# A graph transformer on one core: keys and queries computed with features on partitions, and scores summed over features by TensorE

### What is the reference?

```python
def _transformer_conv(x, src, dst, edge_attr, Wq, bq, Wk, bk, Wv, bv, We, Ws, bs):
    q = x @ Wq + bq
    k = x @ Wk + bk
    v = x @ Wv + bv
    e = edge_attr @ We
    kj = k[src] + e
    alpha = jnp.sum(q[dst] * kj, axis=-1) / jnp.sqrt(jnp.float32(D))
    amax = jax.ops.segment_max(alpha, dst, num_segments=N)
    p = jnp.exp(alpha - amax[dst])
    denom = jax.ops.segment_sum(p, dst, num_segments=N)
    w = p / denom[dst]
    msg = (v[src] + e) * w[:, None]
    agg = jax.ops.segment_sum(msg, dst, num_segments=N)
    return agg + x @ Ws + bs
...
for i in range(L):                      # L = 3, D = 64
    x = _transformer_conv(x, src, dst, edge_attr, Wq[i], ...)
    x = jax.nn.relu(x)
    if i < L - 1:
        x = _layer_norm(x, ln_gamma[i], ln_beta[i])
return jax.nn.log_softmax(x, axis=1)
...
# second part: 4 heads of 16 features, no bias, no edge features
q = (x @ Wq).reshape(N, H, Dh)
k = (x @ Wk).reshape(N, H, Dh)
v = (x @ Wv).reshape(N, H, Dh)
scores = jnp.einsum('ehd,ehd->eh', q[dst], k[src]) / jnp.sqrt(jnp.float32(Dh))
alpha = _scatter_softmax(scores, dst, N)
agg = jax.ops.segment_sum(alpha[:, :, None] * v[src], dst, num_segments=N)
return agg.reshape(N, D) @ Wo
```

### Which lines change?

Queries are no longer multiplied with the activations as weights but with the weights `wq` stationary, one 512-column product, so that they come out with two edges' features on the 128 partitions; keys likewise in two 64-row halves (one product in the fourth layer). ScalarE adds the query bias as it copies PSUM out; VectorE adds the key bias in the instruction that multiplies keys by queries. The sum over features, a VectorE reduction before, is now four products on TensorE with the `products` tile as weights and a matrix of zeros and ones (2 columns, 8 in the fourth layer) moving; VectorE reads the result from PSUM. Values keep their form, with 64 columns a product. TensorE's `scores(g)` comes first in iteration `g`; VectorE's `scores(g)` comes after `row_stats`, and `row_masks` now comes before `weighted_values`. PSUM, the setup's bias columns and the constants are arranged to fit.

```diff
 def queries(g):
...
-                    if l < 3:
-                        nc.tensor.matmul(psQ[:, :], ones3[:, :], bias_of(l, 2), start=True, stop=False)
-                    for q in range(4):
-                        ins = nc.tensor.matmul(psQ[:, q * P:(q + 1) * P], xT[:, b, q * P:(q + 1) * P], wq[:, l, :, :] if l < 3 else wq1[:, :, :],
-                                               start=(l == 3), stop=(l == 3 or q == 3))
-                    ins.then_inc(q_ready.sem, 1)
+                    nc.tensor.matmul(psQ[:, :], (wq[:, l, :, :] if l < 3 else wq1[:, :, :]).rearrange("p b d -> p (b d)"), xT[:, b, :],
+                                     start=True, stop=True).then_inc(q_ready.sem, 1)
+
+                def keys(g):
+                    l, b = g // K, g % 2
+                    after(pe, prod_done, g - 1)
+                    after(pe, fT_ready, g)
+                    if l < 3:
+                        by_pair = fT[:, b, :].rearrange("p (q j n) -> p j q n", j=2, n=P)
+                        for j in range(2):
+                            ins = nc.tensor.matmul(psK[j * D:(j + 1) * D, :], wkv[:, l, 0:D], by_pair[:, j], start=True, stop=True)
+                    else:
+                        ins = nc.tensor.matmul(psK[:, :], wk1[:, :, :].rearrange("p b d -> p (b d)"), fT[:, b, 0:512], start=True, stop=True)
+                    ins.then_inc(k_ready.sem, 1)
 
-                def keys_and_values(g):
+                def values(g):
                     l, b = g // K, g % 2
-                    kv = psKV[b] if l < 3 else psKV[0]
-                    w = fT[:, b, :]
+                    v, w = values_of(g), fT[:, b, :]
                     after(pe, pv_done, g - 2 if l < 3 else g - 1)
                     after(pe, fT_ready, g)
                     if l < 3:
                         after(pe, xT_ready, g)
-                        for h in range(2):
-                            nc.tensor.matmul(kv[:, h * 512:(h + 1) * 512], ones3[:, :], bias_of(l, 0), start=True, stop=False)
-                            for s in range(4 * h, 4 * h + 4):
-                                nc.tensor.matmul(kv[:, s * P:(s + 1) * P], w[:, s * P:(s + 1) * P], wkv[:, l, :], start=False, stop=False)
-                            for q in range(2 * h, 2 * h + 2):
-                                ins = nc.tensor.matmul(kv[:, :].rearrange("p (c d) -> p c d", c=C)[:, 2 * q:2 * q + 2, D:2 * D],
-                                                       xT[:, b, q * P:(q + 1) * P], ws[:, l, :, :], start=False, stop=(q % 2 == 1))
-                    else:
+                        nc.tensor.matmul(v, ones3[:, :], bias_of(l, 1), start=True, stop=False)
+                        for s in range(C):
+                            nc.tensor.matmul(v[:, s * D:(s + 1) * D], w[:, s * P:(s + 1) * P], wkv[:, l, D:2 * D], start=False, stop=False)
                         for q in range(4):
-                            ins = nc.tensor.matmul(kv[:, q * 256:(q + 1) * 256], w[:, q * P:(q + 1) * P], wkv1[:, :, :], start=True, stop=True)
-                    ins.then_inc(kv_ready.sem, 1)
+                            ins = nc.tensor.matmul(v[:, q * P:(q + 1) * P], xT[:, b, q * P:(q + 1) * P], ws[:, l, :, :], start=False, stop=(q == 3))
+                    else:
+                        for q in range(4):
+                            ins = nc.tensor.matmul(v[:, q * P:(q + 1) * P], w[:, q * P:(q + 1) * P], wv1[:, :, :], start=True, stop=True)
+                    ins.then_inc(v_ready.sem, 1)
+
+                def scores(g):
+                    l = g // K
+                    column, n = (column1, 2) if l < 3 else (column4, 2 * NH)
+                    after(pe, prod_done, g)
+                    after(pe, dif_ready, g - 1)
+                    for q in range(4):
+                        ins = nc.tensor.matmul(psS[:, q * n:(q + 1) * n], prodT[:, q * P:(q + 1) * P], column[:, :], start=True, stop=True)
+                    ins.then_inc(alpha_ready.sem, 1)
...
                     for g in range(lo - AHEAD, hi):
                         third = l == 0 and g + AHEAD < BLOCKS
+                        if lo <= g < hi:
+                            scores(g)
                         if lo <= g + 1 < hi:
                             turn_own(g + 1)
                             turn_rows(g + 1)
...
                             queries(g + 1)
-                            keys_and_values(g + 1)
+                            keys(g + 1)
+                            values(g + 1)
...
                 def keep_queries(g):
                     after(act, q_ready, g)
                     after(act, prod_done, g - 2)
-                    nc.scalar.copy(qs[:, g % 2, :, :], psQ[:, :].rearrange("p (c d) -> p c d", c=C)).then_inc(q_kept.sem, 1)
+                    if g < L3:
+                        nc.scalar.activation(qT[:, g % 2, :], psQ[:, :], ACT.Identity, bias=kq_bias[:, g // K, 1:2]).then_inc(q_kept.sem, 1)
+                    else:
+                        nc.scalar.copy(qT[:, g % 2, :], psQ[:, :]).then_inc(q_kept.sem, 1)
...
+                def products(g):
+                    l, b = g // K, g % 2
+                    after(dve, k_ready, g)
+                    after(dve, q_kept, g)
+                    if l < 3:
+                        stt(prodT[:, :], psK[:, :], kq_bias[:, l, 0:1], qT[:, b, :], ALU.add, ALU.mult).then_inc(prod_done.sem, 1)
+                    else:
+                        tt(prodT[:, :], psK[:, :], qT[:, b, :], ALU.mult).then_inc(prod_done.sem, 1)
 
                 def scores(g):
                     l, b = g // K, g % 2
                     H = head_count(l)
-                    after(dve, kv_ready, g)
-                    after(dve, q_kept, g)
-                    tt(prod[:, :, :], kv_of(g)[:, :, 0:D], qs[:, b, :, :], ALU.mult).then_inc(prod_done.sem, 1)
-                    after(dve, prod_done, g)
-                    am = heads(alpha[:, b, :], l)
-                    rsum(am.rearrange("p h c -> p c h"), prod[:, :, :].rearrange("p c (h f) -> p c h f", h=H), AX.X).then_inc(c_link, 1); alpha_done = mark()
-                    need(alpha_done)
+                    after(dve, alpha_ready, g)
+                    alpha = psS[:, 0:C * H].rearrange("p (c h) -> p h c", h=H)
+                    am = alpha
...
                     for g in range(lo - AHEAD, hi + back):
                         if lo <= g < hi:
-                            scores(g)
+                            products(g)
...
                         if lo <= g - back < hi:
                             row_stats(g - back)
+                        if lo <= g < hi:
+                            scores(g)
                         if l == 0 and 0 <= g < BLOCKS:
                             node_stats(g, 2)
-                        if lo <= g < hi:
-                            weighted_values(g)
                         if lo <= g - back < hi:
                             row_masks(g - back)
                         if lo <= g < hi:
+                            weighted_values(g)
                             sums(g)
```

More of the change, by code:

```diff
@@ L136, in gnn_kernel @@
         eps = sb("eps", [P, 1])
+        column1 = sb("column1", [P, 2])
+        column4 = sb("column4", [P, 2 * NH])
+        kq_bias = sb("kq_bias", [P, 3, 2])
         wkv = sb("wkv", [P, 3, 2 * D])
@@ L139, in gnn_kernel @@
         ws = sb("ws", [P, 3, 2, D])
-        wkv1 = sb("wkv1", [P, 2, 2 * D])
+        wk1, wv1 = sb("wk1", [P, 2, D]), sb("wv1", [P, 2, D])
         wq1 = sb("wq1", [P, 2, D])
@@ L156, in gnn_kernel @@
         psQ = ctx.enter_context(nc.psum_tensor("psQ", [P, 512], F32))
-        psKV = [ctx.enter_context(nc.psum_tensor(f"psKV{i}", [P, 1024], F32)) for i in (0, 1)]
+        psV = ctx.enter_context(nc.psum_tensor("psV", [P, 1024], F32))
+        psK = ctx.enter_context(nc.psum_tensor("psK", [P, 512], F32))
+        psS = ctx.enter_context(nc.psum_tensor("psS", [P, 512], F32))
         before = ctx.enter_context(ExitStack())
@@ L211, in gnn_kernel @@
         bsum = st("bsum", [1, 3, 4, D])
+        bcol = brow[:, :, :, :].rearrange("o l (r b) d -> o l r b d", b=2)
         bsplit = st("bsplit", [1, 3, 3, 4, D], BF16)
@@ L225, in gnn_kernel @@
         xT = sb("xT", [P, 2, 4 * P])
[L226 to L229, removed]
+        qT = sb("qT", [P, 2, 4 * P])
+        prodT = sb("prodT", [P, 4 * P])
+        pv = prodT[:, :].rearrange("p (c d) -> p c d", c=C)
         floor = sb("floor", [P, NH * C])
@@ L254, in gnn_kernel @@
         fix, fa, fb, fc, fcen = (sb("f_" + s, [P, D]) for s in ("ix", "a", "b", "c", "cen"))
-        faggT = pv[0:D, 0:2, :].rearrange("p c d -> p (c d)")
+        faggT = prodT[0:D, 0:P]
         fsm = sb("fsm", [P, 16])
@@ L284, in gnn_kernel @@
             sem(s) for s in ("split_made", "bias_in", "bias_mm", "w_centred", "w_made", "w_scaled"))
-        flags_made, flags_T, flags_kept, setup_n, hist_done = (
-            sem(s) for s in ("flags_made", "flags_T", "flags_kept", "setup_n", "hist_done"))
```

(76 more changed lines are left out.)

### What does the profiler show before the change?

How to read it: one execution, slowest core, us unless ns; L and a number is a source line. 1 busy time by engine, 2 the same in 40 slices (tenths; PEclk the granted TensorE clock), 3 DMA queues, 4 the chain that set the end, 5 groups by cost and what they waited for, 6 DMA issues and landing times. The chain is left out here.

```text
span 3491.4 us, 44851 instructions
## 1 busy us (share of the span) xinstructions
PE 2120.5 (61%) x11023; PEld 1607.1 (46%) x11023; DVE 2834.2 (81%) x8912; ACT 1653.6 (47%) x5452; POOL 2295.5 (66%) x2371
## 2 busy tenths in 40 slices
PE   6746876777777377777656666663544444444442
PEld 1125665666666266666445555553333333333331
DVE  8966796999999778888869999998676776777675
ACT  0015776666666378888736666665111111111111
POOL 7777777665565177777367556550777777777774
PEclk7768897888888688888867788776666666666665
DMA  3149855555555255665433333331211111111110
GB/s 62 26 106 279 242 173 146 141 144 145 146 138 141 84 159 174 181 177 172 148 81 102 106 102 96 105 102 43 57 48 45 48 49 45 45 48 49 46 40 21
DMA packets 413495, 372.10 MB, mean 107 GB/s; under 512 B 259419, under 2 KB 265807, under 8 KB 413237
## 3 DMA queue, kind: packets, MB, share of 16 engines
q1 hardware_dynamic: 335501, 295.73, 28.1%
q0 software_dynamic: 75520, 73.10, 10.8%
q10 hardware_dynamic: 2216, 0.42, 0.1%
HBM read 206.51 MB, written 167.29 MB: 107 GB/s over the span
## 5 line engine op out<-in xcount | busy, mean ns | idle before, releaser
L551 POOL DMA_INDIRECT T<-rows,rowL x784 | 747.8, 954 | 246.3 <-issue 236.8
L551 POOL DMA_INDIRECT T<-x_and_rows,src_i x392 | 379.9, 969 | 226.3 <-issue 116.4
L551 POOL DMA_INDIRECT T<-rows,rowF x392 | 374.5, 955 | 228.4 <-PE psT L693 116.6
L551 POOL DMA_INDIRECT x<-in_x,dst_i x392 | 393.0, 1003 | 136.2 <-issue 131.9
L554 POOL DMA_INDIRECT out<-yout,out_i x392 | 390.4, 996 | 127.6 <-issue 118.5
L739 PE MATMUL psKV<-wkv,fT 128*128 128x128 f32 x2352 | 394.6, 318 | 0.0
L739 PEld LDWEIGHTS psKV<-wkv,fT 128*128 128x128 f32 x2352 | 333.6, 219 | 84.5 <-issue 84.5
L1302 DVE SCALAR_TENSOR_TENSOR XS<-XS,cont,V 128x64 f32<-128x64 f32 x1173 | 334.9, 286 | 38.6
L1336 DVE SCALAR_TENSOR_TENSOR acc<-acc,ex,prod 128x64 f32<-128x64 f32 x1173 | 334.2, 285 | 37.3 <-issue 0.3
L712 PE MATMUL psX<-ident,XS 128*128 128x128 f32 x588 | 134.0, 372 | 323.7 <-DVE XS L1302 323.7
L724 PE MATMUL psQ<-wq,xT 128*128 128x128 f32 x1568 | 323.9, 372 | 7.1 <-ACT xT L919 7.1
(11 more groups left out here) (308 smaller groups left out, 5657.5 us busy)
## 6 DMA issues: line engine op xcount, KB each, us to landing
acc_rows<-acc SPq DMA_DIRECT2D x196, 256.0 KB, 2.4
rows<-yout SPq DMA_DIRECT2D x147, 256.0 KB
V<-rows SPq DMA_DIRECT2D x147, 256.0 KB, 3.3
rows<-nval SPq DMA_DIRECT2D x96, 256.0 KB, 2.9
S<-rows SPq DMA_DIRECT2D x96, 256.0 KB, 3.9
T<-in_edge_attr SPq DMA_DIRECT2D x81, 256.0 KB
T<-in_edge_attr SPq DMA_DIRECT2D x66, 224.0 KB
T<-rows,rowL POOLq DMA_INDIRECT x784
```

The source lines that it names most:

```text
L551: nc.gpsimd.indirect_dma_start(tile, None, table, bass.IndirectOffsetOnAxis(index, 0)).then_inc(semaphore, 16)
```

### How long did it take before?

| | |
|---|---|
| median of 3 runs | 3498.35 us (3494.84 to 3518.4) |
| the profiled execution's own time | 3493.34 us |
| its span | 3491.4 us |
| busy: VectorE, GpSimd, TensorE, ScalarE | 81%, 66%, 61%, 47% |

### What happened to the run time?

Slower: a run takes 10.9% more time than it did.

The changed kernel takes 3879.99 us (median of 4 runs, 3874.68 to 3898.85) where the kernel before took 3496.6 us beside it. The ratio is 1.1095, 95% interval 1.106 to 1.113: slower by about 383 us. The profiled execution has a span of 3880.4 us.

What follows compares the result with a forecast made beforehand. VectorE was taken as busiest in the first three layers, GpSimd's indirect-DMA issue as bounding the fourth and nearly the second. 3498 + 125 (second) + 60 (third) + 10 (fourth) gave about 3690 us, range 3590 to 3770.

Steps and rivals of the forecast that it cites:

- the saved reduction would be outweighed by the wait of VectorE for `rstd`: First three layers: 0.69 us saved a block, about 100 us at most, against ScalarE's work including rstd 1.7 to 2.5 later.
- the second layer would lose about 125 us: Second layer: a block takes 12.3 to 13.9 us instead of about 10.3, some 2.5 us x 49 lost.
- The bounds 6.1 to 7.7 for `rmask`: Second layer: rmask starts 6.1 to 7.7 us after the product, 5.5 before; VectorE gets there after 3.5.
- the third layer would lose about 60 us: Third layer: the second layer's delay leaves 14.3 to 15.2 us a block for 13.1, about 60 us lost.
- The single query product: TensorE, behind the score sum: gives back some of the delay, at best about 1 us.
- the first layer would be near zero: First layer: more VectorE work stands ahead of rmask, and the 0.7 us saved roughly pays for the wait.
- the fourth layer would stay at GpSimd's floor but for 10 us: Fourth layer: GpSimd's 20.2 us a block stays unless the lower clock stretches the loop past it; 10 us added.
- The other way out: First and third layers: rstd ready before VectorE asks, saving 0.7 us x 98, about 3430 us; any faster result given 0.07.

### Why the direction of the prediction was right and its size was not

**The main cause.** The sum over features was moved from VectorE, where it took 0.69 us a block, to the head of TensorE's in-order iteration, between VectorE's product and TensorE's turning of the next block. Behind that turning, on in-order ScalarE, stand the exponentials and `rstd` that VectorE needs for the block at hand. So the sum became a link of a loop over three engines, and in this loop it takes 1.9 us at TensorE's lower clock (1.05 us in most blocks of the first layer). At the same time `row_masks`, which waits for `rstd`, was put ahead of `weighted_values`, so that VectorE had nothing to fill the wait with. VectorE stood idle 419.6 us there in the first three layers. With only the sum put back the kernel took 3654 us of 3880 (one run); with VectorE's whole order put back as well 3494 us, the time of the kernel before (ratio 0.998). So, taken in that sequence, 226 us belong to the sum on TensorE, 160 to the order, none to the new products. The two overlap: with only `weighted_values` put back ahead of `row_masks`, the sum left on TensorE, 142 us came back.

**That the saved reduction would be outweighed by the wait of VectorE for `rstd`: right.** In the second layer `rmask` was forecast 6.1 to 7.7 us after the product; in the changed kernel it came after 7.5 us in block after block (1551.12 to 1558.64 in one of them). That the wait is the cause and not a companion is shown by the run that only moved `row_scales`, which makes `rstd`, forward on ScalarE: 3650 us, 230 less, with the same instructions.

**That the second layer would lose about 125 us: nearly right, 145.** In the middle of the layer a block took 13.65 us from product to product, where 12.3 to 13.9 were forecast, and 10.5 before (mean of 1300 to 1700 us), where about 10.3 was taken. The bounds 6.1 to 7.7 for `rmask` do not quite follow from their own terms: 5.5 us, and 1.7 to 2.5 more, less up to 1, are 6.2 to 8.0.

**That the third layer would lose about 60 us, by the same step as the second: the step that failed most, 122.** The prediction moved everything behind TensorE's turning back by 1.7 to 2.5 us, the product and the sum, in both layers. That fits the second, where the turning before began 0.11 us after the product. In the third layer of the kernel before, three VectorE instructions (`shift`, `RS` twice) stand between the end of `spread` and the product, and TensorE began turning during them, 1.42 us ahead of the product:

```profile
2209.83 0.63 PE L712 MATMUL psX<-ident,XS 128*128 128x128 f32 x4 [2.96 <-DVE XS L1302]
...
2211.26 0.68 DVE L1271 TENSOR_TENSOR prod<-psKV,qs 128x512 f32<-128x512 f32 x1
```

In the changed kernel it begins 2.53 us after the product:

```profile
2303.43 0.74 DVE L1326 SCALAR_TENSOR_TENSOR prodT<-psK,kq_bias,qT 128x512 f32<-128x512 f32 x1
...
2304.23 1.86 PE L789 MATMUL psS<-column,prodT 128*128 128x2 f32 x8 [5.45 <-DVE prodT L1326]
...
2305.95 1.09 PE L742 MATMUL psX<-ident,XS 128*128 128x128 f32 x4
...
2306.84 1.92 PE L723 MATMUL psT<-ident,T 128*128 128x128 f32 x8
...
2308.55 1.91 PE L751 MATMUL psQ<-xT,wq 128*128 128x512 f32 x2
...
2311.65 0.17 DVE L1442 TENSOR_TENSOR rmask<-rstd,own 128x8 f32<-128x8 f32 x1 [3.48 <-ACT rstd L1020]
```

That is 3.95 us later, not 1.7 to 2.5: the lead that TensorE had was lost with the new wait for the product. `rmask` came 8.2 us after the product where it came after 6.25 before, and with `weighted_values` behind it 7.7 us for 6.8 lay between it and the next product. A block took 15.9 us from product to product in the middle of the layer where 14.3 to 15.2 were forecast, and 13.06 before, where 13.1 was taken. The single query product, meant to give back about 1 us, took 1.91 us itself, where the four products took 2.08 us at the lower clock in the second layer of the kernel before: little was given back but the bias product ahead of them, 0.6 us at that clock. The turning of the rows was at the lower clock in most blocks of this layer before the change too (median 421 ns a transpose, 2100 to 2400 us, in both kernels), so its length is not what the layer lost.

```profile
L693 PE MATMUL psT<-ident,T x184: 272/421/421, 2105.9 to 2394.1; 128*128 128x128 f32 x184
...
L723 PE MATMUL psT<-ident,T x152: 421/421/421, 2102.6 to 2386.9; 128*128 128x128 f32 x152
```

(Least, median and greatest ns; first line the kernel before, second line the changed one.) What the lost lead costs by itself was not tried in a run; it is read from the two traces.

**That the first layer would be near zero: wrong, 56 us lost.** The saved 0.69 us did pay for the later `rstd`: `rmask` came 7.3 us after the product (median, 700 to 1100 us) as it did before, 7.4. But `weighted_values`, 0.9 us with its scan, stood ahead of `rmask` before and stands behind it now, and the forecast left that out here: from `rmask` to the next product are 6.5 us for 5.6. VectorE waited 1.4 us a block where it had not waited before:

```profile
DVE rmask L1442 <- ACT rstd L1020: 52.0, 36, 2.8
```

**That the fourth layer would stay at GpSimd's floor but for 10 us: wrong, 55 us lost.** In the changed kernel VectorE waited there 3.4 us a block for `rstd`, GpSimd's first store then waited 1.15 us a time for `yout` (40.4 us in 35 waits between 2900 and 3700 us, none before), and a block took 21.3 us from product to product for 20.4 before (medians, 2900 to 3400 us): the loop had grown past the 20.2 us taken for GpSimd. `rmask` came no later after the product than before (7.4 us for 8.0); what grew is the way from it to the next product (13.9 for 12.3), where `weighted_values` and its scans, 1.4 us, now stand.

```profile
DVE rmask L1448 <- ACT rstd L1020: 127.7, 38, 3.4
```

With the sum back on VectorE, cut to a quarter, or with only `weighted_values` put back ahead of `row_masks`, this layer took 1019, 1024 and 1023 us, for 1016 before: the floor again, or near it.

**The setup** was not in the sum. It ended 11.7 us later, but the runs of the variants ended theirs between 563.3 and 587.1 us, so little of it can be put down to the change.

The forecast loss was 192 us (3498 to 3690), the measured one 383. The mechanism and its sign held, and the second layer came out nearly as forecast. The third layer was priced as if TensorE had no lead to lose there, the first without the work that now stands behind the wait, and the fourth as if there were room. The other way out, that ScalarE would hand over `rstd` before VectorE asks, did not occur in any layer.

### What carries over to other kernels?

Before an operation is moved to an engine that looks half idle, follow what stands behind it there: in an in-order engine that prepares the next block, anything put at the head of the iteration and fed by this block's result ties the two blocks together. Here nearly all of its length, at the clock that the engine has after waiting, was paid once a block in the third layer (with three quarters of the sum left out it took 0.6 us for 1.87, and a block 1.3 us less) and about seven tenths in the second (0.9 us less). The new wait also takes away the lead that the engine had: look up, layer by layer, when it started before. Microseconds saved on the busiest engine are worth nothing when it then waits for a chain through the others; so price the chain from the product back to the product, engine by engine, in every layer, a "floor" layer included. And do not change the order of the waiting engine in the same step: work that does not need the late result belongs in front of the wait.

### What did the runs show of the hardware that was not expected?

In the second layer TensorE's clock made the loop longer, and not only the added instructions. The eight transposes of the rows took 1.04 us in many blocks of the kernel before, and 1.91 us in nearly all blocks of the changed one:

```profile
L693 PE MATMUL psT<-ident,T x224: 272/273/422, 1408.4 to 1692.7; 128*128 128x128 f32 x112
...
L723 PE MATMUL psT<-ident,T x176: 421/421/421, 1404.3 to 1692.7; 128*128 128x128 f32 x176
```

TensorE's pause ahead of the block had grown from 2.6 to 3.6 us on average (99.3 us in 38 waits, 108.0 in 30), and the granted clock between 1400 and 1700 us fell from 0.85 to 0.75. In the third layer the pause was 4.1 us already before the change, and the median transpose 421 ns in both kernels. With only the sum put back, the pause in the second layer was 3.1 us and the median 421 ns; with the order put back too, 2.5 us and 294 ns, a mixture of both lengths. In the fourth layer the granted clock fell from 0.66 to 0.58 (2900 to 3400 us). What the clock alone costs here was not tried apart. The two durations are those of the engine's two levels, 2.4 and 1.2 GHz. The Trainium skill, "TensorE: Matmul & The Clock Gate", Part 1, says that the clock gate knows only these two states and goes by how busy the engine has been recently. By that rule the traces agree: the longer pauses and the lower level go together.

The sum itself is nearly all weight loading, 1.78 of its 1.87 us in the block at 1551.92 us. Each of its eight passes streams 2 columns and has a median load of 333 ns in the second and third layers, 192 ns in the first, where the clock was mostly up (granted 0.86, 700 to 1100 us):

```profile
L789 PEld LDWEIGHTS psS<-column,prodT x240: 286/333/338, 1401.7 to 1799.2; 128*128 128x128 f32 x120
...
L789 PEld LDWEIGHTS psS<-column,prodT x280: 186/192/338, 607.3 to 1089.0; 128*128 128x128 f32 x140
```

(The columns after the count are least, median and greatest ns, and first and last start; first line second layer, second line first layer.)
